# The keys stage strip by strip, three scalings on GpSimd, and the product of u with the skip weight in the ordering stage

**Trace summary.** How to read it: one execution, slowest core, us unless ns; L and a number is a source line. 1 busy time by engine, 2 the same in 40 slices (tenths; PEclk the granted TensorE clock), 3 DMA queues, 4 the chain that set the end, 5 groups by cost and what they waited for, 6 DMA issues and landing times. The chain is left out here.

```text
span 10084.7 us, 94535 instructions
## 1 busy us (share of the span) xinstructions
PE 6243.1 (62%) x23268; PEld 3723.0 (37%) x23268; DVE 6405.4 (64%) x11785; ACT 3637.8 (36%) x6466; POOL 3302.6 (33%) x3279
## 2 busy tenths in 40 slices
PE   0299996424444556881299996424444556776999
PEld 0144444313333333330144444313333333335776
DVE  4788993425555667885888972425555667997333
ACT  1121225633333334662121225634343334555211
POOL 0000004667777772000000004667777771001000
PEclk9999996555555557995699996555555558997999
DMA  4111115657776554332111115757776553333552
GB/s 128 58 42 39 45 43 169 231 137 211 216 211 145 145 128 111 117 104 54 59 46 34 45 44 178 231 133 214 217 214 141 144 127 106 104 103 95 112 109 62
DMA packets 799043, 1223.22 MB, mean 121 GB/s; under 512 B 293892, under 2 KB 640237, under 8 KB 783569
## 3 DMA queue, kind: packets, MB, share of 16 engines
q1 hardware_dynamic: 601324, 813.07, 27.1%
q0 software_dynamic: 162240, 366.93, 15.2%
q10 hardware_dynamic: 35253, 40.60, 1.5%
HBM read 693.69 MB, written 584.29 MB: 127 GB/s over the span
## 5 line engine op out<-in xcount | busy, mean ns | idle before, releaser
L619 PE MATMUL ps_c<-padded,taps 96*96 96x392 f32 x4608 | 1585.0, 503 | 29.1 <-ACT gate L660 29.1
L619 PEld LDWEIGHTS ps_c<-padded,taps 96*96 96x96 f32 x4608 | 755.1, 166 | 858.9 <-issue 756.5
L854 POOL MEMSET padding<- 128x2304 int32 x2 | 4.0, 2023 | 2416.5 <-POOLq L708 2416.5
L1059 PE MATMUL ps_coef_up<-ident,coef_up 128*96 128x128 f32 x1152 | 313.1, 427 | 669.3 <-ACT coef_up L1229 613.7
L1161 POOL DMA_INDIRECT mid_wf<-rows_up,rec_up x576 | 583.4, 1013 | 318.2 <-DVE rows_up L1199 170.8
L669 ACT ACTIVATE uT<-ps_c,w_conv_b 96x392 f32<-96x392 f32 x256 | 135.5, 578 | 1520.5 <-PE ps_c L619 1520.5
L1153 POOL DMA_INDIRECT wf_up<-mid_wf,rec_up x576 | 599.1, 1040 | 231.6 <-issue 153.6
L1300 POOL DMA_INDIRECT parents_down<-mid_hidden,rec_down x576 | 609.0, 1057 | 180.1 <-issue 128.4
L1309 POOL DMA_INDIRECT mid_hidden<-rows_down,rec_down x576 | 599.6, 1041 | 194.4 <-issue 166.8
L1059 PE MATMUL ps_base_down<-ident,base_down 128*96 128x128 f32 x1152 | 313.6, 427 | 552.3 <-DVE base_down L1355 552.3
L1193 DVE TENSOR_TENSOR_SCAN scanT_up<-coefT_up,scanT_up,ps_base_up 96x256 f32<-96x256 f32 x576 | 397.7, 730 | 359.5 <-PE ps_base_up L1059 338.8
(11 more groups left out here) (509 smaller groups left out, 15502.5 us busy)
## 6 DMA issues: line engine op xcount, KB each, us to landing
mid_wf<-wf_w_w SPq DMA_DIRECT2D x98, 1536.0 KB, 6.1
mid_sorted<-sorted_up SPq DMA_DIRECT2D x288, 384.0 KB
sorted_down<-mid_sorted SPq DMA_DIRECT2D x288, 384.0 KB
bands_gp<-mid_band_rows SPq DMA_DIRECT2D x48, 840.0 KB, 6.8
mid_gate<-gate ACTq DMA_DIRECT2D x128, 294.0 KB, 2.6
mid_uT<-uT SPq DMA_DIRECT2D x128, 294.0 KB
uT_w_w<-mid_uT SPq DMA_DIRECT2D x98, 384.0 KB
mid_nat<-nat_w_w SPq DMA_DIRECT2D x98, 384.0 KB, 7.1
```

What stands on the lines that cost most here:

```text
L619: last = pe.matmul(f["ps_c"][slot][0:HALF, h, 0:TILE], s.taps[:, h * TAPS + tap, :], f["padded"][:, h, m * TROWS + tap // 3:m * TROWS + ta ...
L1059: last = pe.transpose(bank[0:HALF, h, j * 128:(j + 1) * 128], src[:, j, h * HALF:(h + 1) * HALF], s.ident[:, :])
```

**Starting point.**

| What | Value |
|---|---|
| Time, median of 3 runs (lowest to highest) | 10107.71 us (10085.02 to 10110.64) |
| Profiled execution: its time, its span | 10086.55 us, 10084.7 us |
| TensorE matmul busy | 6243.1 us (62%) |
| VectorE busy | 6405.4 us (64%) |
| ScalarE busy | 3637.8 us (36%) |
| GpSimd busy | 3302.6 us (33%) |
| Granted TensorE clock, mean share of full speed | 0.739 |
| Moved by DMA | 1223.22 MB, mean 121 GB/s, densest slice 231 GB/s |

**Task.**

```python
nrm = np.linalg.norm(f, axis=1) + 1e-08
cos = (f[e_u] * f[e_v]).sum(1) / (nrm[e_u] * nrm[e_v])
wgt = np.exp(1.0 - cos)                  # tree: only the order of 1 - cos counts
...
xn = (x - mu) * rsqrt(var + EPS) * norm1_w + norm1_b
xs, z = split(xn @ in_proj_w.T, 2)
u = silu(depthwise_conv(xs) + conv_b)
dts = softplus(low_rank(u)); w = exp(dts * A); feat = dts * Bs * u
Hh = tree_scan(feat, w)                  # up the tree, then down
y = Cs * Hh + Ds * u
y = layer_norm(y) * silu(z)
x = x + y @ out_proj_w.T
x = x + mlp(layer_norm(x))
```

**Change tried.** In the keys stage VectorE works strip by strip from the start: it waits for the strip it needs alone, and takes the sum of squares, the centring and the variance in among the products. The variance of a strip is finished during the next strip. GpSimd scales strips 0 to 2, VectorE strip 3. The weights are loaded from SyncE's queue, behind the strips; the taps are made in strip 2. In the order stage VectorE multiplies `nat_w` by `Ds` in place, after it has made the features, and the tile is stored after the weights' tile instead of before it. The product in the output stage goes away. Cut from the diff are blank lines and the declarations of the semaphores `xn_scaled`, `inverse_ready` and `skip_ready`.

```diff
+SQUARES = [("length", 0), ("var", 0), ("length", 1), ("var", 1), ("length", 2), ("var", 2), ("length", 3), ("length", 4),
+           ("var", 3)]
 def keys_stage(nc, s, layer):
...
             for img in range(B):
                 p0, k = img * (HW // STRIP), HW // STRIP - 1
                 sp.dma_start(rows[STRIP][p0:p0 + k, :, :], x_rows[p0 + 1:p0 + 1 + k, 0]).then_inc(s.rows_in[STRIP], 16)
+            s.load_weights(sp, layer)
             for j in range(STRIP):
-                sp.wait_ge(s.xn_ready, STRIP * base + j + 1)
+                if j < STRIP - 1:
+                    sp.wait_ge(s.xn_scaled, (STRIP - 1) * base + j + 1)
+                else:
+                    sp.wait_ge(s.xn_ready, base + 1)
                 sp.dma_start(xn_rows[:, j], rows[j][:, :, :]).then_inc(s.keys_stored, 16)
             sp.wait_ge(s.keys_ready, base + 1)
             sp.dma_start(s.edge_keys.rearrange("k (p f) -> p k f", p=STRIPS),
...
         @block.scalar
         def _(act):
-            s.load_weights(act, layer)
-            for j in range(STRIP + 1):
-                act.wait_ge(s.rows_in[j], 16 * (base + 1) * (B if j == STRIP else 1))
-                if j >= 1 or layer >= 1:
-                    act.wait_ge(s.squares_used, (2 * STRIP + 1) * base + j)
-                act.activation(squares[:, :, :], rows[j][:, :, :], ACT.Square).then_inc(s.squares_ready, 1)
+            def square(which, j):
+                spot = SQUARES.index((which, j))
+                last = (which, j) == ("var", STRIP - 1)
+                if which == "length":
+                    act.wait_ge(s.rows_in[j], 16 * (base + 1) * (B if j == STRIP else 1))
+                else:
+                    act.wait_ge(s.centred, STRIP * base + j + 1)
+                if not last and spot + len(SQUARES) * base > 0:
+                    act.wait_ge(s.squares_used, len(SQUARES) * base + spot)
+                act.activation((prod if last else squares)[:, :, :], rows[j][:, :, :], ACT.Square).then_inc(s.squares_ready, 1)
+            def deviation(j):
+                act.wait_ge(s.var_ready, STRIP * base + j + 1)
+                act.activation(var[:, j, :], var[:, j, :], ACT.Sqrt).then_inc(s.std_ready, 1)
+            square("length", 0)
+            for j in range(1, STRIP):
+                square("var", j - 1)
+                square("length", j)
+                deviation(j - 1)
+            square("length", STRIP)
+            square("var", STRIP - 1)
             act.wait_ge(s.n2_ready, base + 1)
             act.activation(n2[:, :, :], n2[:, :, :], ACT.Sqrt).then_inc(s.lengths_ready, 1)
-            for j in range(STRIP):
-                act.wait_ge(s.centred, STRIP * base + j + 1)
-                act.wait_ge(s.squares_used, (2 * STRIP + 1) * base + STRIP + 1 + j)
-                act.activation(squares[:, :, :], rows[j][:, :, :], ACT.Square).then_inc(s.squares_ready, 1)
-            act.wait_ge(s.var_ready, base + 1)
-            act.activation(var[:, :, :], var[:, :, :], ACT.Sqrt).then_inc(s.std_ready, 1)
+            deviation(STRIP - 1)
             act.wait_ge(s.weights_in, 16 * s.weight_loads * (base + 1))
             act.activation(s.w["exp_A"][:, :], s.w["exp_A"][:, :], ACT.Exp)
+        @block.gpsimd
+        def _(pool):
+            for j in range(STRIP - 1):
+                pool.wait_ge(s.inverse_ready, STRIP * base + j + 1)
+                pool.tensor_tensor(rows[j][:, :, :], rows[j][:, :, :], var[:, j, :].unsqueeze(2).to_broadcast([STRIPS, HW, C]),
+                                   ALU.mult).then_inc(s.xn_scaled, 1)
         @block.vector
         def _(dve):
...
             dve.memset(rows[STRIP][:, :, :], 1.0).then_inc(s.last_row_blank, 1)
             link(dve.memset(dots[:, :, :, :], 0.0))
             link(dve.memset(norms[:, :, :, :], 1.0))
-            for j in range(STRIP + 1):
-                dve.wait_ge(s.squares_ready, (2 * STRIP + 1) * base + j + 1)
-                ins = dve.tensor_reduce(n2[:, j, :], squares[:, :, :], AX.X, ALU.add)
-                ins.then_inc(s.squares_used, 1)
-            dve.wait_ge(s.squares_used, (2 * STRIP + 1) * base + STRIP + 1)
-            dve.nop().then_inc(s.n2_ready, 1)
+            def summed(which, j):
+                spot = SQUARES.index((which, j))
+                dve.wait_ge(s.squares_ready, len(SQUARES) * base + spot + 1)
+                out, src = (n2, squares) if which == "length" else (var, prod if j == STRIP - 1 else squares)
+                dve.tensor_reduce(out[:, j, :], src[:, :, :], AX.X, ALU.add).then_inc(s.squares_used, 1)
+                dve.wait_ge(s.squares_used, len(SQUARES) * base + spot + 1)
+            def variance(j):
+                summed("var", j)
+                ts(var[:, j, :], var[:, j, :], 1.0 / C, EPS, ALU.mult, ALU.add).then_inc(s.var_ready, 1)
+            def inverse(j):
+                dve.wait_ge(s.std_ready, STRIP * base + j + 1)
+                dve.reciprocal(var[:, j, :], var[:, j, :]).then_inc(s.inverse_ready, 1)
+                if j == STRIP - 1:
+                    dve.wait_ge(s.inverse_ready, STRIP * (base + 1))
+            def scale(j):
+                tt(rows[j][:, :, :], rows[j][:, :, :], var[:, j, :].unsqueeze(2).to_broadcast([STRIPS, HW, C]),
+                   ALU.mult).then_inc(s.xn_ready, 1)
             for j in range(STRIP):
+                dve.wait_ge(s.rows_in[j], 16 * (base + 1))
                 link(tt(prod[:, 0:HW - 1, :], rows[j][:, 0:HW - 1, :], rows[j][:, 1:HW, :], ALU.mult))
                 link(dve.tensor_reduce(dots[:, 0, j, 0:HW - 1], prod[:, 0:HW - 1, :], AX.X, ALU.add))
+                if j >= 1:
+                    variance(j - 1)
+                dve.wait_ge(s.rows_in[j + 1], 16 * (base + 1) * (B if j + 1 == STRIP else 1))
                 link(tt(prod[:, :, :], rows[j][:, :, :], rows[j + 1][:, :, :], ALU.mult))
                 link(dve.tensor_reduce(dots[:, 1, j, :], prod[:, :, :], AX.X, ALU.add))
+                if j >= 1:
+                    inverse(j - 1)
+                summed("length", j)
+                if j == 2:
+                    s.make_taps(dve, layer, link)
                 link(dve.tensor_reduce(mean[:, j, :], rows[j][:, :, :], AX.X, ALU.add))
                 link(ts(mean[:, j, :], mean[:, j, :], 1.0 / C, None, ALU.mult))
-                ins = tt(rows[j][:, :, :], rows[j][:, :, :],
-                         mean[:, j, :].unsqueeze(2).to_broadcast([STRIPS, HW, C]), ALU.subtract)
-                ins.then_inc(s.centred, 1)
+                tt(rows[j][:, :, :], rows[j][:, :, :],
+                   mean[:, j, :].unsqueeze(2).to_broadcast([STRIPS, HW, C]), ALU.subtract).then_inc(s.centred, 1)
                 dve.wait_ge(s.centred, STRIP * base + j + 1)
-                dve.wait_ge(s.squares_ready, (2 * STRIP + 1) * base + STRIP + 1 + j + 1)
-                dve.tensor_reduce(var[:, j, :], squares[:, :, :], AX.X, ALU.add).then_inc(s.squares_used, 1)
-            dve.wait_ge(s.squares_used, (2 * STRIP + 1) * (base + 1))
-            ts(var[:, :, :], var[:, :, :], 1.0 / C, EPS, ALU.mult, ALU.add).then_inc(s.var_ready, 1)
+            summed("length", STRIP)
+            dve.nop().then_inc(s.n2_ready, 1)
+            variance(STRIP - 1)
             dve.wait_ge(s.lengths_ready, base + 1)
             link(ts(n2[:, :, :], n2[:, :, :], 1e-8, None, ALU.add))
             link(tt(norms[:, 0, :, 0:HW - 1], n2[:, 0:STRIP, 0:HW - 1], n2[:, 0:STRIP, 1:HW], ALU.mult))
             link(tt(norms[:, 1, :, :], n2[:, 0:STRIP, :], n2[:, 1:STRIP + 1, :], ALU.mult))
+            inverse(STRIP - 1)
+            scale(STRIP - 1)
             link(dve.reciprocal(norms[:, :, :, :], norms[:, :, :, :]))
             link(tt(dots[:, :, :, :], dots[:, :, :, :], norms[:, :, :, :], ALU.mult))
             ts(dots[:, :, :, :], dots[:, :, :, :], -1.0, 1.0, ALU.mult, ALU.add).then_inc(s.keys_ready, 1)
-            dve.wait_ge(s.std_ready, base + 1)
-            link(dve.reciprocal(var[:, :, :], var[:, :, :]))
-            for j in range(STRIP):
-                tt(rows[j][:, :, :], rows[j][:, :, :],
-                   var[:, j, :].unsqueeze(2).to_broadcast([STRIPS, HW, C]), ALU.mult).then_inc(s.xn_ready, 1)
-            s.make_taps(dve, layer, link)
             dve.sem_clear(s.keys_step)
...
             def turn(t):
                 if t + 2 < OTILES:
                     load(t + 2)
-                sp.wait_ge(s.nat_ready, first + t + 1)
-                sp.dma_start(nat_t[t], v["nat"][t % 3][:, :, :]).then_inc(s.nat_stored[t % 3], 16)
                 sp.wait_ge(s.feat_ready, first + t + 1)
                 sp.wait_ge(s.w_ready, first + t + 1)
                 sp.dma_start(wf_t[t], v["wf"][t % 2][:, :, :]).then_inc(s.wf_stored[t % 2], 16)
+                sp.wait_ge(s.skip_ready, first + t + 1)
+                sp.dma_start(nat_t[t], v["nat"][t % 3][:, :, :]).then_inc(s.nat_stored[t % 3], 16)
             sp.wait_ge(s.weights_blank, 5 * (layer + 1))
             load(0)
...
```

(6 more changed lines are left out.)

**After the run.** The edit saved 2.2% of the run time.

The changed kernel takes 9875.81 us (median of 3 runs, 9875.17 to 9877.52) against 10107.71 us before: ratio 0.9777, 95% interval 0.9755 to 0.9799.

What follows compares the result with a forecast made beforehand. The prediction took VectorE, working alone, to bound the keys stage and, as busiest engine, the output stage, with GpSimd's second scatter ending the order stage: 10108 - 200 - 75 + 15 = 9848 us, range 9770 to 9920.

Steps and rivals of the forecast that it cites:

- 200 us gained in the keys stages: Keys stages: strip-by-strip work starts VectorE earlier and moves three scalings off it; 200 us saved for both layers.
- 75 us gained in the output stages: Output stages: VectorE, the busiest engine, loses 46.5 us a layer; 75 us of 93 taken for both layers.
- 15 us lost in the order stages: Order stages: the later store delays the next load by about 1 us; 15 us charged for both layers.
- VectorE was to start at about 77 us: Layer 0's keys stage: products of strip 0 need only its rows, so VectorE can start at about 77 us.
- the last strip was to be scaled at 285 us: Layer 0's keys stage: after about 205 us of VectorE work, the last strip is scaled at 285 us, not 387.7.
- the next stage was to begin near 300 us: End of layer 0's keys stage: one store outstanding, not four; next stage near 300 us, 105 us saved.
- contention between GpSimd and VectorE: Keys stages: 105 us saved in layer 0, but 200 us for both layers after some contention; 10 us taken off.
- the loads: Layer 0's keys stage before the change: VectorE's first sum comes after 58.2 us idle behind the loads.
- the product itself was to be free: Order stage: the product, 0.95 us a tile, is added where VectorE has 232 us idle over 49 tiles.
- the later store holds back the next load by about 1 us: Order stage: storing the tile later delays the next load by about 1 us; 15 us charged for both layers.
- VectorE as the limit: Output stage: VectorE is its busiest engine and loses 46.5 us a layer; 75 us of 93 gained for both.
- waits for TensorE in layer 0: Layer 0's output stage: part of the saving may become waits for TensorE, so 75 us of 93 for both layers.

**Why the prediction was right, and which steps missed.**

The main cause: the new keys stage. It alone takes the kernel to 9897.1 us (ratio 0.9788, 0.9771 to 0.9804), while the moved product alone leaves it at ratio 1.0002 (0.9991 to 1.0013). The keys stages went from 340.5 and 338.5 us to 229.6 and 230.1 us, 219.3 us together. The forecast of 9848 us, range 9770 to 9920, held 9875.81 us, and 9900.53 us in the second measurement of the changed kernel. It was the sum of three terms: 200 us gained in the keys stages, 75 us gained in the output stages and 15 us lost in the order stages. The first was nearly right; the other two were mis-sized.

**The keys stage, forecast to gain 200 us, gained 219.3.** Nothing runs beside this stage, so what VectorE no longer does or waits for is saved whole. VectorE was to start at about 77 us and started at 75.45; the last strip was to be scaled at 285 us and was at 284.5; the next stage was to begin near 300 us and began at 294.7. For contention between GpSimd and VectorE the forecast took off 10 us; 3.4 us a layer came. Three kernels share the gain out, in layer 0: with only the weights' loads moved from ScalarE's queue to SyncE's the stage falls from 340.5 to 296.5 us (44.0); the strip-by-strip order, with all scalings on VectorE, brings it to 243.5 us (53.0); three scalings on GpSimd bring it to 229.6 us (13.9). Layer 1 has 44.4, 50.1 and 13.9.

The 44 us were ScalarE's time: in the kernel before it issued the layer's weight loads ahead of its first square, and was stuck in single ones for 4 to 15 us. Three rows of the timeline of the kernel before (ACT is ScalarE, ACTq its queue):

```profile
85.68 14.66 ACTq L2256 DMA_DIRECT2D w_out_norm_b<-in_L_conv_out_norm_b  x1
100.37 9.24 ACTq L2256 DMA_DIRECT2D w_out_proj<-in_out_proj_w  x1
...
124.10 4.68 ACT L109 ACTIVATE squares<-rows 112x5376 f32<-112x5376 f32 x1
```

The forecast put this idle time down to "the loads"; it was the queue of the engine that makes the squares. The 53 us are mostly waits in which VectorE and ScalarE took turns. With the loads moved, VectorE still stood idle 34.8 us ahead of its sums of squares, 29.0 of them after the first square had begun (5.0 of these until the load of the fifth strip had landed), and 19.3 us ahead of the variance sums; and the way from the last scaling to the next stage took 16.5 us, against 10.2 us with the strip-by-strip order. That is 54.6 us, of which 53.0 came.

**The order stage, forecast to lose 15 us, lost 50.9.** The step that failed is the reason given for the 15 us: the product itself was to be free, as VectorE had 232 us of idle time, and only "the later store holds back the next load by about 1 us". The load is held back by that much: in the changed kernel the load of u is issued 1.85 us behind the store of the weights' tile (1659.16 and 1661.01 us), in the kernel before it was 0.85 us (1756.19 and 1757.04). But the tiles aren't the path. The last tile of the first part is stored at 1771.1 us, and GpSimd's first scatter goes on to 1803 us. The stage is two scatters of 196 instructions, with VectorE's ranking of the records between them, and the idle time that VectorE has is no room beside them: a scatter instruction that starts while the product runs ends about 0.84 us after it and takes up to 1.68 us instead of 0.97.

The trace of layer 0's order stage bears this out instruction by instruction. In the changed kernel 44 of the 392 scatter instructions start while one of the 49 new products runs; all 44 take over 1.2 us, together 31 us more than undisturbed ones. Another 49 start inside one of VectorE's two older operations of this size, the sum of step and soft and the product with exp_A, and of the remaining 299 none takes over 1.2 us. The reverse order costs nothing: where such an operation starts inside a scatter, the operation keeps its 0.96 us and the scatter takes 1.01 us at most. From its first instruction to its last, the first scatter went from 264.1 to 279.3 us and the second from 264.7 to 275.5 us. That is 26.0 us more, against 25.9 us of stage, so nothing is left over for the later store. Without the product the scatters' means fall back from 1112 and 1068 ns to 1026 and 1017 ns, close to the 1023 and 1011 ns before the change, and the stage to 575.3 us. A product with two plain operands instead of a repeated one does the same harm (1.68 us again).

The Trainium skill, SBUF — State Buffer, section "Who interferes with whom", says that a VectorE instruction with two SBUF inputs contends with a GpSimd instruction that reads SBUF, as the two engines share a port pair under an exclusive lock, and that issue order decides who blocks. The trace agrees where VectorE comes first: 1.68 us for the scatter that comes second. Where the scatter comes first the measurement differs from a lock that lasts for the whole instruction: VectorE's operation keeps its 0.96 us.

**The output stages, forecast to gain 75 us, gained 48.8.** The forecast took VectorE as the limit, and allowed 18 of the 93 us for waits for TensorE in layer 0. In layer 1, where VectorE has a last normalisation to do as well, VectorE is the limit: 41.6 of 46.5 us came, and most tiles take 14.34 us instead of 15.32, about the product's 0.95 us less. In layer 0 it isn't. There 7.2 us came between these two executions, and even that is hardly clear of noise: over all the profiles the stage lasts 712.2 to 719.2 us without the product in it and 718.2 to 721.9 us with it. The rest turned into a wait, and one for ScalarE. One row of the kernel before and one of after, the reciprocals (`RECIPROCAL`, on VectorE) of the statistics in layer 0's output stage:

```profile
L1518 DVE RECIPROCAL stats_o<-stats_o 128x4 f32<-128x4 f32 x49 | 8.8, 179 | 50.5 <-ACT stats_o L1626 50.5
```

```profile
L1563 DVE RECIPROCAL stats_o<-stats_o 128x4 f32<-128x4 f32 x49 | 8.8, 179 | 93.8 <-ACT stats_o L1670 93.8
```

VectorE comes sooner to the wait for ScalarE's square root and waits 43.3 us longer. With the moved product alone it is 93.4 us too. The beat of the tiles doesn't change at all. Two tiles of the kernel before, then two of after:

```profile
4209.91 3.35 DVE L1557 RECIPROCAL stdT_o<-stdT_o 96x512 f32<-96x512 f32 x1 [0.50 <-ACT stdT_o L1637]
...
4223.56 3.35 DVE L1557 RECIPROCAL stdT_o<-stdT_o 96x512 f32<-96x512 f32 x1 [0.50 <-ACT stdT_o L1637]
```

```profile
4113.94 3.35 DVE L1601 RECIPROCAL stdT_o<-stdT_o 96x512 f32<-96x512 f32 x1 [0.50 <-ACT stdT_o L1681]
...
4127.59 3.35 DVE L1601 RECIPROCAL stdT_o<-stdT_o 96x512 f32<-96x512 f32 x1 [0.50 <-ACT stdT_o L1681]
```

A tile takes 13.65 us in both. Already in the kernel before VectorE had the statistics ready (4206.94 us) before ScalarE had loaded the table for their square root (4207.60 us), so the product lay in slack. Which of ScalarE's and TensorE's turns sets the 13.65 us was not tried.

The sum shows how the terms stand: 200 + 75 - 15 = 260 us forecast, 219.3 + 48.8 - 50.9 = 217.2 us in these stages. The two wrong terms were 62 us too favourable, and the keys term, 19 us too modest, hid a part of that. That the time fell into the range is therefore in part luck; the range was wide enough for the moved product to be worth nothing, which it is.

**What to carry to other kernels.**

In a stage that one engine walks through alone, as the keys stage here, a wait is worth its whole length: look first at what the feeding engine does ahead of its first useful instruction, and at buffers that are handed to and fro. Idle time of an engine is no room for work if the work blocks the engine that sets the stage's length; see which instructions of that engine would start while the new work runs. Before work is moved from one stage to another, work out what each stage waits for last: here the output stages, which lost it, gained at most 7 and 42 us of 46.5, and the order stages, which got it, lost 25 us a layer.

**What the runs showed of the hardware.**

GpSimd scales a strip of 112 x 5376 elements in 9.18 us where VectorE takes 5.76 us, 1.6 times as long. Beside it VectorE's sums kept their 5.70 to 5.75 us. Its `tensor_scalar` instructions, which make the taps (the convolution's weights laid out as 96 x 96 matrices), did not keep their time: of the 18 taps of layer 0, which began at 197.81 us while GpSimd's scaling ran from 192.24 to 201.42 us, the view of their source shows the longest at 3676 ns and the median at 265.

```profile
L2308 DVE TENSOR_SCALAR taps<-ident,w_conv_w x18: 265/265/3676, 197.8 to 206.3; 96x96 f32<-96x96 f32 x18
```

So one tap waited out the scaling, by its length the first (197.81 + 3.68 = 201.49), and here too the one that came second waited. The reverse order, a scaling that starts while VectorE is in a tap or a product, does not occur in these traces. The Trainium skill, SBUF — State Buffer, section "Who interferes with whom", says that a sum (`tensor_reduce`) never contends on this chip and that `tensor_scalar` can. The trace agrees: 5.70 to 5.75 us for the sums beside the scaling, 3.68 us for the tap.
